# A state-space layer: half of the output weights kept on chip, bf16 copies of the input weights, four turned states, and zeros added in two slots

### What is the reference?

```python
proj = einsum('bld,od->blo', xn, W_in)            # x_s, z (2048 each), B, C (16 each), dt (64)
x_s = silu(conv4(x_s) + conv_b)
dt = softplus(einsum('blr,dr->bld', dt, W_dt) + b_dt)
# scan over l, state h[d, n], n = 0..15
h = exp(dt[..., None] * A) * h + dt[..., None] * B * x_s[..., None]
y = einsum('bdn,bn->bd', h, C) + x_s * D
y = y * silu(z)
mixer = layernorm(xn + einsum('bld,od->blo', y, W_out)) * ln_g + ln_b
out = x + mixer + einsum('bsk,nk->bsn', xn, CB) * (SCB / 127) + bias
```

### What does the change do?

Six buffers of output units: a unit that two successive half tiles share is used twice, so that 6 units instead of 12 are loaded per tile. The halves of a tile alternate in order. In the first window each input weight is written back to HBM in bf16 and later read from there, by the sync engine, which also issues the tile loads. The state has 4 places instead of 8, the turned state 4 instead of 3, and `do_y` runs three slots behind. The carry is read between two scans. The first projection moves one slot up. In slots 5 and 7 TensorE adds four matmuls of an all-zero block of the identity to `pY_t`. The buffer `xin` is gone, `ff` takes its part, and the dt rows of later windows go through HBM.

```diff
-NH = 3
+NH = 4
+LAG = 3
-        wo = [sb("wo_" + c, [128, 4, 512], BF16) for c in "abc"]
+        wo = [sb("wo_" + c, [128, 4, 512], BF16) for c in "abcdef"]
-        hb = [sb("hb_a", [128, 4, T], BF16), sb("hb_b", [128, 4, T], BF16)]
-        hT = [sb("hT_" + c, [128, NTB, 128], BF16) for c in "abc"]
+        hb = sb("hb", [128, NH, T], BF16)
+        hT = [sb("hT_" + c, [128, NTB, 128], BF16) for c in "abcd"]
...
+        def wo_units(q):
+            e = q % 2
+            return [6 * e + r for r in range(6)] if q // 2 % 2 == 0 else [11 - 6 * e - r for r in range(6)]
...
             def turn_h(g):
                 sync.wait_ge(vS, g + 1)
                 if g >= NH:
                     sync.wait_ge(pY, g - NH + 1)
-                sync.dma_start_transpose(out=hT[g % NH][:], in_=hb[b % 2][:, n, :]).then_inc(qH[g % NH], 16)
+                sync.dma_start_transpose(out=hT[g % NH][:], in_=hb[:, g % NH, :]).then_inc(qH[g % NH], 16)
+            def wx_keep(p):
+                if p < NJ:
+                    sync.wait_ge(qWx, 16 * (p + 1))
+                    sync.dma_start(out=h_Wx[p].rearrange("p (k c) -> p k c", c=128), in_=wx[:]).then_inc(qWxs, 16)
...
+            def wx_load(p):
+                if NJ <= p < NSTEP:
+                    sync.wait_ge(qWxs, 16 * NJ)
+                    sync.wait_ge(pXS, 2 * p)
+                    sync.dma_start(out=wx[:], in_=h_Wx[p % NJ].rearrange("p (k c) -> p k c", c=128)).then_inc(qWxl, 16)
...
-                    if n == 0 and q is not None and q >= 1:
-                        wo_load(6 * q + 1)
-                        wo_load(6 * q + 2)
+                    if q is not None and q % 2 == 0 and n in (13, 15):
+                        wo_load(6 + 3 * q + (n - 13) // 2)
+                    if q is not None and q % 2 == 1 and n in (1, 4, 6, 8):
+                        wo_load(6 + 3 * (q - 1) + {1: 2, 4: 3, 6: 4, 8: 5}[n])
...
+                    if n == 4 and kind1 == "z":
+                        wz_load(s + 1)
...
+                    if n == 12 and kind2 == "x":
+                        wx_load(s + 3)
...
+                    if more and s >= 0 and n in (5, 7):
+                        for k in range(4):
+                            tensor.matmul(pYt[0:64, 0:512], identb[0:64, 64:128], Wdt[0:64, 0:512], start=False, stop=False)
...
-                    if 0 <= 16 * s + n - 2:
-                        do_y(16 * s + n - 2)
+                    if 0 <= 16 * s + n - LAG:
+                        do_y(16 * s + n - LAG)
...
             def scan(g):
                 vector.wait_ge(pX, g + 1)
                 vector.wait_ge(aE, g + 1)
-                if g >= 8:
-                    vector.wait_ge(pY, g - 7)
+                if g >= NH:
+                    vector.wait_ge(qH[g % NH], 16 * (g // NH))
...
             def end_batch(b):
-                    vector.tensor_copy(out=carry[:, c0:c0 + 4], in_=hb[b % 2][:, :, T - 1]).then_inc(vK, 1)
+                vector.wait_ge(vS, 4 * b + 4)
+                vector.tensor_reduce(out=carry[:, 4 * b % (NJ * NS):4 * b % (NJ * NS) + 4], in_=hb[:, :, T - 1:T],
+                                     axis=mybir.AxisListType.X, op=ALU.max).then_inc(vK, 1)
```

More of the change, by code:

```diff
@@ L53, in build_nc @@
     h_yg = dscr("h_yg", [128, NJ, L], BF16)
+    h_Wx = dscr("h_Wx", [NJ, 128, NK * 128], BF16)
+    h_Wz = dscr("h_Wz", [NJ, 128, NK * 128], BF16)
+    h_dt = dscr("h_dt", [NW, 128, T], BF16)
     stk = ExitStack()
@@ L66, in build_nc @@
             "pX", "pY", "pXS", "pCV", "pDT", "pLN", "pZ", "pOU", "pT")]
-        aC, aE, aXS, aU, aDT, aZ, aYS, aOY, aOF, aST, aRS, aSM, aS2, aR2, aSQ, aV, aFR = [sem(n) for n in (
-            "aC", "aE", "aXS", "aU", "aDT", "aZ", "aYS", "aOY", "aOF", "aST", "aRS", "aSM", "aS2", "aR2", "aSQ", "aV", "aFR")]
+        aC, aE, aXS, aU, aDT, aZ, aYS, aOA, aOB, aST, aRS, aSM, aS2, aR2, aSQ, aV, aFR = [sem(n) for n in (
+            "aC", "aE", "aXS", "aU", "aDT", "aZ", "aYS", "aOA", "aOB", "aST", "aRS", "aSM", "aS2", "aR2", "aSQ", "aV", "aFR")]
         vC, vS, vK, vTI, vXN, vBD, vR, vT2, vO = [sem(n) for n in (
@@ L74, in build_nc @@
             "qC", "qCW", "qWS", "qXW", "qXL", "qLN", "qWx", "qWz")]
+        qWxs, qWzs, qWxl, qWzl, qDS, qDL = [sem(n) for n in ("qWxs", "qWzs", "qWxl", "qWzl", "qDS", "qDL")]
         qX1 = [sem("qX1a"), sem("qX1b"), sem("qX1c")]
@@ L77, in build_nc @@
         qXS = [sem("qXSa"), sem("qXSb")]
-        qH = [sem("qHa"), sem("qHb"), sem("qHc")]
+        qH = [sem("qHa"), sem("qHb"), sem("qHc"), sem("qHd")]
         qYS = [sem("qYSa"), sem("qYSb")]
         qDT = [sem("qDTa"), sem("qDTb")]
-        qWO = [sem("qWOa"), sem("qWOb"), sem("qWOc")]
+        qWO = [sem("qWO" + c) for c in "abcdef"]
         qYT = [sem("qYTa"), sem("qYTb")]
@@ L215, in x2_wait, with o_half, ff_first @@
                 eng.wait_ge(qX2[k % 2], 16 * ((NOT if k % 2 == 0 else 0) + k // 2 + 1))
-        ygt_tail = [ygt[:], hb[0][:, 0:2, :].rearrange("p a (b c) -> p (a b) c", c=128)]
-        xres_tail = [xres, xin]
+        def wo_units(q):
+            e = q % 2
+            return [6 * e + r for r in range(6)] if q // 2 % 2 == 0 else [11 - 6 * e - r for r in range(6)]
+        def o_half(q):
+            return wo_units(q)[0] // 6
+        def ff_first(q):
+            return q // 2 % 2 == 0
+        wo_slot = {k: k for k in range(6)}
+        wo_loads = [(k, k, None) for k in range(6)]
+        wo_count = [1] * 6
+        wo_use = []
+        for q_ in range(NOQ):
+            for r_, unit_ in enumerate(wo_units(q_)):
+                wo_use.append((wo_slot[unit_], wo_count[wo_slot[unit_]]))
+                if q_ % 2 == 0:
+                    slot_ = wo_slot.pop(unit_)
+                    nxt_ = wo_units(q_ + 1)[r_]
+                    wo_slot[nxt_] = slot_
+                    wo_loads.append((nxt_, slot_, 6 * q_ + r_))
+                    wo_count[slot_] += 1
+        ygt_tail = [ygt[:], hb[:, 0:2, :].rearrange("p a (b c) -> p (a b) c", c=128)]
+        xres_tail = [xres, dA[0]]
         out_tail = [rr, ysb]
@@ L246, in _, with wo_load @@
                 sync.dma_start(out=h_xnT[:, :, tok(i)], in_=xnT[:, :, tok(i)]).then_inc(qXS[0], 16)
-            def wo_load(u):
-                if u >= NOQ * 6:
+            def wo_load(l):
+                if l >= len(wo_loads):
                     return
-                if u >= 3:
-                    sync.wait_ge(pOU, u - 2)
-                else:
-                    sync.wait_ge(qWS, 16 * 12)
-                src = h_WoU[u % 12].rearrange("p (k o) -> p k o", o=512)
-                sync.dma_start(out=wo[u % 3][:], in_=src).then_inc(qWO[u % 3], 16)
+                unit, slot, use = wo_loads[l]
+                if use is None:
+                    sync.wait_ge(qWS, 16 * 12)
+                else:
+                    sync.wait_ge(pOU, use + 1)
+                src = h_WoU[unit].rearrange("p (k o) -> p k o", o=512)
+                sync.dma_start(out=wo[slot][:], in_=src).then_inc(qWO[slot], 16)
             def turn_h(g):
@@ L279, in _ @@
                         turn_h(16 * s + n)
-                    if n == 0 and q is not None and q >= 1:
-                        wo_load(6 * q + 1)
-                        wo_load(6 * q + 2)
+                    if q is not None and q % 2 == 0 and n in (13, 15):
+                        wo_load(6 + 3 * q + (n - 13) // 2)
+                    if q is not None and q % 2 == 1 and n in (1, 4, 6, 8):
+                        wo_load(6 + 3 * (q - 1) + {1: 2, 4: 3, 6: 4, 8: 5}[n])
+                    if s == NJ - 1 and n in (5, 7, 9, 11, 13, 15):
+                        wo_load((n - 5) // 2)
+                    if q is not None and q % 2 == 0 and n == (7 if j == 0 else 1):
+                        t = q // 2
+                        if t >= 1:
+                            sync.wait_ge(pOU, 6 * q)
+                        if t % NTB == 0:
+                            for k in range(2):
+                                sync.wait_ge(qYS[k], 16 * (NJ // 2) * (t // NTB + 1))
+                        sync.dma_start(out=ygt[:], in_=h_yg[:, :, tok(t)]).then_inc(qYT[0], 16)
+                    if q is not None and q % 2 == 0 and n == 3:
+                        t = q // 2
+                        if t >= 1:
+                            sync.wait_ge(pOU, 6 * q)
+                        if t == 0:
+                            sync.wait_ge(qXS[0], 16 * NTB)
+                        sync.dma_start(out=xnt[:], in_=h_xnT[:, :, tok(t)]).then_inc(qXL, 16)
+                    if n == 1 and j == NJ - 1 and s >= 0 and w + 1 < NW:
+                        sync.wait_ge(qDS, 16 * NTB * (w + 1))
+                        sync.wait_ge(pDT, s + 1)
+                        sync.dma_start(out=dtp[:], in_=h_dt[w + 1]).then_inc(qDL, 16)
                     if n == 2 and i is not None:
@@ L286, in _ @@
                         sync.dma_start(out=h_xnT[:, :, tok(i)], in_=xnTt[:]).then_inc(qXS[1], 16)
+                    if n == 3:
+                        wx_keep(s + 2)
```

(183 more changed lines are left out.)

105 lines of the change are left out of this document (51 added, 54 removed).

### What does the profiler show before the change?

How to read it: one execution, slowest core, us unless ns; L and a number is a source line. 1 busy time by engine, 2 the same in 40 slices (tenths; PEclk the granted TensorE clock), 3 DMA queues, 4 the chain that set the end, 5 groups by cost and what they waited for, 6 DMA issues and landing times.

```text
span 3552.8 us, 63572 instructions; the slowest of 8 cores (3494.4 to 3552.8 us)
## 1 busy us (share of the span) xinstructions
PE 2392.4 (67%) x21376; PEld 1638.1 (46%) x21376; DVE 2626.0 (74%) x1337; ACT 2079.8 (59%) x2410; POOL 1438.5 (40%) x1328
## 2 busy tenths in 40 slices
PE   2656767765677776675568777676657767677759
PEld 1444545554444454443345445454444444445434
DVE  3867888888777776775977778677687776677746
ACT  4556776664565665664456656665545556566632
POOL 2523222227334334343844444343483434334333
PEclk9777887887888888887788888888878878888879
DMA  5589888886899999899689999999969988999893
GB/s 113 93 151 145 152 152 140 132 146 107 152 199 203 168 195 196 182 187 204 115 167 201 207 199 179 185 207 181 186 117 198 184 184 166 185 188 179 185 237 119
DMA packets 1308652, 602.79 MB, mean 170 GB/s; under 512 B 1227248, under 2 KB 1227504, under 8 KB 1308144
## 3 DMA queue, kind: packets, MB, share of 16 engines
q1 hardware_dynamic: 1265488, 474.38, 70.0%
q0 software_dynamic: 42848, 124.34, 16.5%
HBM read 303.42 MB, written 48.23 MB: 99 GB/s over the span
## 4 chain that ended last, share of the span: by engine, by line
DMA 24%; PE 23%; issue 15%; DVE 14%; ACT 10%; SPq 10%; POOL 3%; DVEq 0%; ACTq 0%; POOLq 0%
DMA wo_c<-h_WoU 8%; SPq L263 7%; DVE hb_a L728 7%; DVE hb_b L728 6%; PE pM_t L386 5%; PE pY_t L379 5%; DMA hT_a<-hb_b 3%; PE pX_b L360 3%; PE pM_t L489 3%; PE pM_t L444 2%; DMA hT_c<-hb_a 2%; DMA hT_b<-hb_b 2%; ACT dA_c L613 2%; ACT dA_b L613 2%; DMA hT_c<-hb_b 2%
## 5 line engine op out<-in xcount | busy, mean ns | idle before, releaser
L624 ACT ACTIVATE ff<-pM_t,st 128x512 f32<-128x512 f32 x48 | 37.3, 777 | 549.0 <-PE pM_t L489 549.0
L379 PE MATMUL pY_t<-CD,hT_a 128*128 128x128 bf16 x2736 | 243.1, 240 | 155.5 <-DMA hT_a<-hb_b 88.0
L379 PE MATMUL pY_t<-CD,hT_c 128*128 128x128 bf16 x2728 | 244.9, 242 | 126.8 <-DMA hT_c<-hb_a 71.8
L379 PE MATMUL pY_t<-CD,hT_b 128*128 128x128 bf16 x2728 | 241.9, 240 | 123.8 <-DMA hT_b<-hb_a 79.0
L386 PE MATMUL pM_t<-xnT,wx 128*128 128x512 bf16 x1024 | 311.0, 447 | 17.6 <-DMA wx<-Wx 10.1
L871 POOL TENSOR_TENSOR rr<-xres,ff 128x512 f32<-128x512 f32 x48 | 61.0, 1271 | 646.4 <-ACT ff L624 637.3
L379 PEld LDWEIGHTS pY_t<-CD,hT_a 128*128 128x128 bf16 x2736 | 202.0, 109 | 243.9 <-issue 210.1
L379 PEld LDWEIGHTS pY_t<-CD,hT_c 128*128 128x128 bf16 x2728 | 203.2, 110 | 217.7 <-issue 185.5
L379 PEld LDWEIGHTS pY_t<-CD,hT_b 128*128 128x128 bf16 x2728 | 200.2, 109 | 213.4 <-issue 180.6
L386 PE MATMUL pM_t<-xnT,wz 128*128 128x512 bf16 x1024 | 264.4, 393 | 0.0
L360 PE MATMUL pX_b<-BD,dtuT_a 128*128 128x128 bf16 x2048 | 181.2, 240 | 89.6 <-DVE hb_b L728 56.5
(11 more groups left out here) (189 smaller groups left out, 6700.0 us busy)
## 6 DMA issues: line engine op xcount, KB each, us to landing
wo_a<-h_WoU SPq DMA_DIRECT2D x96, 512.0 KB, 5.7
wo_b<-h_WoU SPq DMA_DIRECT2D x96, 512.0 KB, 5.0
wo_c<-h_WoU SPq DMA_DIRECT2D x96, 512.0 KB, 5.5
wx<-Wx POOLq DMA_DIRECT2D x64, 256.0 KB, 7.3
wz<-Wz POOLq DMA_DIRECT2D x64, 256.0 KB, 5.3
xin<-x POOLq DMA_DIRECT2D x28, 512.0 KB, 8.2
ygt<-h_yg POOLq DMA_DIRECT2D x28, 512.0 KB, 7.4
xres<-x POOLq DMA_DIRECT2D x28, 512.0 KB, 9.2
```

Of the source, the lines that this page charges most:

```text
L379: ins = tensor.matmul(pYt[:, tok(tb)], hT[g % NH][:, tb, :], CD[:, n, tb, :], start=False, stop=(n == NS - 1 and tb % 4 == 3))
L624: scalar.activation(out=ff[:, 0:512], in_=M0, func=AF.Identity, scale=st1[:, qp // 2, 2:3], bias=st1[:, qp // 2, 1:2]).then_inc(aOY, 1)
```

### How long did it take before?

| | before |
|---|---|
| median of 3 runs | 3574.6 us (3572.97 to 3587.22) |
| profiled execution: own time, span | 3554.36 us, 3552.8 us |
| VectorE busy | 2626.0 us (74%) |
| TensorE busy | 2392.4 us (67%) |
| ScalarE busy | 2079.8 us (59%) |
| GpSimd busy | 1438.5 us (40%) |
| DMA: hardware queue, software queue | 474.38 MB (70.0% of 16 engines), 124.34 MB (16.5%) |
| HBM read, written | 303.42 MB, 48.23 MB |

### What did the forecast say?

The prediction took transfers to bound the later windows; from 3575 us it took 145 for stalls, added 30 for costs and took 10 for the end, giving 3450 us, range 3310 to 3580.

### Faster or slower?

Run time went down by 10.7%.

| | before | after |
|---|---|---|
| median, 4 runs each | 3573.8 us (3556.1 to 3587.2) | 3187.6 us (3180.8 to 3206.6) |
| ratio, 95% interval | | 0.8932 (0.8864 to 0.9000) |
| profiled span, slowest core | 3552.8 us | 3184.2 us |
| VectorE busy | 74% | 77% |
| TensorE busy; granted clock | 67%; 0.827 | 75%; 0.892 |

A forecast was written before the change was run, and what follows sets the result against it.

The forecast's parts named there:

- Transfers bound the later windows: Later windows, with the output projection: DMA engines, busy 0.93 at 186 GB/s, were taken to set the limit.
- For fewer bytes I had counted 4 us a step: Output unit loads: three of six fewer per step, 1.57 MB, 8 us at that rate, counted as 4 us.
- the sum took 3 us: Later windows: two thirds of a stall in every second step should go, 3 us a step, about 145 us.
- the three loads fewer: Output units: three of a step's six loads, 1.57 MB, are taken away; counted as 4 us.
- 3 us a step from the stall: VectorE's 9.1 us stall behind a late output unit, in every second step: two thirds go, about 145 us over 48 steps.
- The fourth turned state gives some slack: Transposes of states: a fourth turned state and one step more of lag give some slack; no size given.
- The zeros, counted as nothing: TensorE: eight zero matmuls a step, some 2 us, fall into idle slots and hold the clock up; given nothing.
- a cost of 20 to 40 us in the sum: Carry read between two scans: perhaps 0.1 to 0.2 us, 192 times, counted against the change.
- The danger of four places for states instead of eight: Scans wait for late transposes; part of the strongest way to slower, about 3640 us at 1 us more per step; slower 0.16.
- The end gains 10 us: End of the kernel: six loads fewer should gain some 10 us.

### Why the direction was right, the size a third and the reason in part wrong

Single parts of the change were put back or taken alone; each such run is given with its ratio to the kernel before, measured beside it on the same chip. The change itself stands at 0.893.

- **The main cause.** Most of the gain is that TensorE no longer waits for units of output weights (512 KB each, six to a half tile of the output, which is the work of one step). Before, with three buffers, three of the six units were asked for in the same half tile that used them, and in the sync queue behind the transposes of states: from 900 to 3050 us TensorE waited 290 us for units in 40 steps, 7.3 us a step. After, it waits for none, and a step went from 53.7 to 46.1 us. With three buffers and the old order of loads and matmuls put back, and all else changed, the kernel took 3554 us (0.988), waited 319 us for units in that stretch, and a step took 53.7 us again. The kernel before with no unit loads in its loop took 3311 us (0.922). So of the 10.7 points the units make 7.8 when their loads alone are taken out of the kernel before, and 9.5 when they alone are put back into the changed one.
- **"Transfers bound the later windows": wrong.** I read it from a DMA share of 0.93 at 186 GB/s. With all six units loaded for every half tile, but ahead of their use, the later stretch moved 221 GB/s at a share of 1.10, and the kernel took 3216 us (0.896), which the intervals don't tell from the change. The share of busy time of 16 engines was no measure of what was left. The Trainium skill (Perfetto Trace Analysis, Identifying the Most-Contended Engine) says to judge DMA by the use of HBM and not by occupancy, which 16 engines make misleading; this run agrees that the share misled. So the gain was one of time asked in advance, not of bytes. For fewer bytes I had counted 4 us a step (the sum took 3 us); the run shows 0.2 us (0.3 points, 11 us over 48 steps), and its intervals leave room for 0.9 us at most.
- **Luck in the direction.** I credited the three loads fewer, which the run with all six units puts at 0.3 points. The buffers that let a load be issued early, which gave most, I didn't mention.
- **"3 us a step from the stall": the term that was mis-sized.** I took one stall, VectorE's 9 us behind a late unit, gave it to every second step and took two thirds of it. The list of waits by releaser had the sum, 290 us in 40 steps in 94 waits; on average a step had more than two. 7.3 us by 48 steps would have made 350 us, and 3575 - 350 = 3225 us even without the rest.
- **"The fourth turned state gives some slack", left out of the sum without a reason: worth about 75 us once the units are in time.** With three turned states and two slots of lag put back, the kernel took 3259 us (0.914). The kernel before had three and two as well, and with no unit loads in its loop TensorE's wait for turned (transposed) states rose from 207 to 378 us in the same stretch. Two late things stood behind each other in TensorE's order, so the parts don't add up from the old profile.
- **The bf16 weights** are worth some 46 us: read in fp32 throughout, the kernel took 3226 us (0.906). The interval touches that of the change, so that this is not settled.
- **The zeros, counted as nothing: right for the time.** Without the matmuls on zeros the kernel took 3192 us (0.890). Over the cores the granted clock was 0.827 to 0.837 before and 0.891 to 0.906 after. Without the zeros it is 0.872 to 0.884; with the zeros, but three buffers again, 0.855 to 0.861. So both had a part in it. In the kernel before it fell while TensorE stood 6.0 us for a unit: the four matmuls of 512 columns right behind took 1.87 us, at a granted clock of 0.50 (1.2 GHz), four such at 2005.3 us 1.03 us, at 1.00 (2.4 GHz).
- **The carry (a state's last column, read between two scans), a cost of 20 to 40 us in the sum: the wrong sign for VectorE's time.** Scans waited 24 us for the carry, but its read fell from 240 us of VectorE to 31 us, since the copy used before lasted up to 20 us and ended with a GpSimd instruction beside it, while each reduction took 0.16 us. The trace of the kernel before held it; the sum was made without it. How much of the gain this is stays open: with three unit buffers and the reduction, the kernel is 1.2 points faster than before, and 2.9 points are all that is left when the unit loads alone are taken out of the kernel before.
- **The danger of four places for states instead of eight.** VectorE now waits 179 us for turned states directly, but 100 us instead of 625 us for the expansion matmuls that feed a scan; the new wait took the place of a larger one.
- **"The end gains 10 us": wrong**, the part behind the last scan went from 125 to 130 us.

### What carries over to other kernels?

Ahead of a change to loads, sum the waits by releaser over the stretch, and don't scale up one stall; then look at when a load is issued, when its buffer came free and when it is used. A load that waits for a use in the same burst of matmuls, and then for its turn in a queue, is late however few bytes it has, and a busy share of the DMA engines near 1 doesn't say that fewer bytes will help. Buffers enough to ask ahead (37.5 us in the case shown) took away what looked like a limit of bandwidth. And look at the longest instance of each short instruction: a copy of four columns that takes 20 us is waiting for something that no list of waits names.

### What did the hardware show that I had not expected?

The DMA share can pass 1 (1.10 at 221 GB/s, in a run whose time the intervals don't tell from that of the change), so it is no share of a capacity. VectorE's copy of four columns lasted up to 20.23 us beside GpSimd's work, and 79 of the 80 copies that took 0.3 us or more ended within 0.06 us of the end of a GpSimd instruction; a reduction of as many columns took 0.16 us each time. A transpose can take 9 to 10 us from issue to landing among plain loads, as the chain of the changed kernel shows at 1918.2 us (9.1 us) and 2006.9 us (10.3 us), where the median is 3.7 us; with one more slot of lag the first cost VectorE 2.9 us. The matmuls on zeros raised the granted clock by some 0.02 and moved the time by nothing that could be measured.
